# TensorE's warm-up as two fp32 products of 496 columns instead of seven of 128, in a cross-attention kernel on 8 cores

## The chip, the cores and the metric

The kernel runs on the 8 cores of one Trainium2 chip, in two dies of four cores (0 to 3, 4 to 7). Each core takes one batch element, and the cores exchange nothing. The metric is the device time in microseconds (us) of the slowest core, lower is better. TensorE is PE in the profile, VectorE is DVE, ScalarE is ACT, GpSimd is POOL, SyncE is SP.

## The reference

Per batch element, with x and the context (`x_2`) both of 512 channels by 1024 positions (an input of 8 x 512 x 1024 each, fp32):

```
g_x     = (g_w x_2 + g_b)^T                 # positions x 256
theta_x = (theta_w x + theta_b)^T           # positions x 256
phi_x   = phi_w x_2 + phi_b                 # 256 x positions
W  = theta_x phi_x / 1024
y  = (W g_x)^T
wy = w_w y + w_b
wy = bn_gamma * (wy - bn_mean) * rsqrt(bn_var + 1e-5) + bn_beta
return wy + x
```

There is no softmax, so the products can be taken in another order: the kernel forms S = Z Z^T of the context (512 x 512) first, then T (S with phi), M (g with T), L (M with w), and last the output from L and theta.

## The kernel before

All products of data are made on TensorE in a split form: each fp32 operand is kept as a high part (rounded by ScalarE, type fp32r) and a low part (the remainder, made by VectorE), and a product is three passes, high by high, high by low, low by high.

The order on every engine is written out by hand; semaphores alone join the engines. TensorE's program is:

1. The warm-up, `WARM_UP` = 7 fp32 products of a constant 128x128 of ones with itself into bank 7 (L670 and L671). They wait for nothing that is loaded, their result is read by nobody, and bank 7 is first used for data later, by `theta(0)`, whose first product starts the bank afresh. Each fp32 product shows in the trace as two MATMUL and two LDWEIGHTS records.
2. The Gram products of S: the context comes in eight chunks of 128 positions (`ZT`, 256 KB each), and for the first six (`BY_CHUNK`) TensorE does `gram_high` (L612), `gram_low` (L616) and `gram_by_low` (L620), each for four block rows, chunk by chunk; the last two chunks go row by row. Ahead of chunk 0 stands `pe.wait_ge(z_first_rounded, 2)`: ScalarE (L265) and VectorE (L406) each round one half of chunk 0 once its load has landed. Later chunks wait for `z_rounded`, `z_split` and `z_doubled`.
3. Four theta products (L643), mirrored blocks by transposes (L628, L634), T (L607), M (L607), L (L732) and nine output tiles (L607), which VectorE finishes (L485) and the SP and ACT queues store.

SP's queue issues the loads in one order: the eight chunks, then weights and x. The first engine work on a core begins about 1.1 us after the span's start; the load of chunk 0 is issued then as well, so that warm-up and load run side by side.

Of the kernel before, what the change touches and what calls it, by code (L numbers as in the profile page):

```python
# [17 lines left out]
P = 128  # L18
# [6 lines left out]
def xattn(nc, x, ctxT, theta_wT, phi_wT, g_wT, w_wT, columns, phi_b_rows, out):  # L25
    f32 = mybir.dt.float32
# [8 lines left out]
    IB = CI // P  # L35
    HB = CB // 2
    BW = P + 2
    WARM_UP = 7
    BY_CHUNK = 6


# [41 lines left out]
    with ExitStack() as ctx:  # L83
# [47 lines left out]
        bank = [ctx.enter_context(nc.psum_tensor(f"bank{i}", [P, BANK], f32)) for i in range(BANKS)]  # L131
# [33 lines left out]
        WEIGHTS = [(thetaT, thetaTp, theta_w_loaded), (gT, gTp, g_loaded), (wT, wTp, w_loaded)]  # L165
        PHI_HALF = [slice(k * HB, (k + 1) * HB) for k in range(2)]
        one = nc.const_aps.tensor(1.0, (P, P), f32)

        def z_blocks(n):
            return ZT[:, n, :].rearrange("p (a c) -> p a c", c=P)  # L170
# [49 lines left out]
        def _(sp):  # L220
            def load_weights(which, source):
                whole, _, loaded = WEIGHTS[which]
                sp.dma_start(whole[:, :, :], source).then_inc(loaded, 16)
# [39 lines left out]
        def _(act):  # L263
# [6 lines left out]
            def round_weights(which):  # L270
                whole, (high, _), loaded = WEIGHTS[which]
                nc.scalar.copy(high[:, :, :], whole[:, :, :])._wait_ge(loaded, 16).then_inc(w_rounded, 1)
# [327 lines left out]
        def _(pe):  # L600
# [67 lines left out]


            for n in range(WARM_UP):  # L670
                nc.tensor.matmul(bank[7][:, 0:P], one, one, start=True, stop=True)  # L671

# [38 lines left out]
            for part in (HIGH, LOW):  # L713
                mm = nc.tensor.matmul(bank[PHI_SUM_BANK][:, 0:CI], ones_r[:, :], phi_sum_p[part][:, :],  # L714
                                      start=(part == HIGH), stop=(part == LOW))
# [12 lines left out]
            for a in range(IB):  # L728
                pe.wait_ge(m_split, a + 1)
                for m in range(IB):  # L730
                    for q, (s, v) in enumerate(PASSES):
                        mm = nc.tensor.matmul(bank[L_BANK[m]][:, :], Mp[s][:, a, m * P:(m + 1) * P], wTp[v][:, a, :],  # L732
                                              start=(a == 0 and q == 0), stop=(a == IB - 1 and q == len(PASSES) - 1))
# [14 lines left out]
def build(arrays, out_shape):  # L748
    nc = bass.Bass("TRN2", target_bir_lowering=False)  # L749
    args = [nc.dram_tensor(f"{name}_dram", a.shape, mybir.dt.from_np(a.dtype), kind="ExternalInput").ap()  # L750
            for name, a in arrays.items()]
    args.append(nc.dram_tensor("out_dram", out_shape, mybir.dt.float32, kind="ExternalOutput").ap())
    xattn(nc, *args)
    return nc
# [38 lines left out]
```

## Time and profile before

| what | value |
|---|---|
| time, median of 3 runs | 63.67 us (63.53 to 63.8) |
| profiled execution, span of the slowest core (core 5) | 56.5 us; the eight cores 55.7 to 56.5 us |
| what lies around the span, median time less that span | 63.67 - 56.5 = 7.2 us |
| TensorE busy | 52.5 us, 93% |
| VectorE, ScalarE, GpSimd busy | 38.4 us (68%), 29.4 us (52%), 1.9 us (3%) |
| warm-up on core 5 | 14 MATMUL records, 1.11 to 4.44 us |
| mean granted TensorE clock | 0.999 to 1.000 on all cores |

The span runs from the first to the last instruction of one core in one profiled execution. The profile gives that execution's span and no device time of its own, so what lies around the span is worked out against the median. The page describes the slowest core; any view can be had for another core. A MATMUL's duration runs from its start to the modelled end of its result, so durations of neighbours overlap, and the distance between two starts is what one costs in a stream. The granted clock is what the throttle's records say; they begin only some us into the span, so at the start the durations of like instructions tell the clock.

### The profile page before, as it was taken

The page shows a single profiled execution, that of the slowest core. Times are in us where ns is not written, and L with a number is a line of the kernel's source. Part 1 is how long each engine was busy: PE and PEld are TensorE (multiplying, and loading weights), DVE is VectorE, ACT ScalarE, POOL GpSimd, SP SyncE. Part 2 cuts the span into 40 slices and gives each one's busy share as a digit, 9 for nine tenths or more (in the row PEclk, how much of TensorE's full clock was granted, in tenths as well). Part 3 has the DMA queues.
Part 4 walks back from the last instruction along what each step waited for, and adds up shares of the span by engine and source line. Part 5 has one row for each costly group of instructions (what it writes and reads, how often), then busy time and mean ns, then how long its engine had stood idle before and what let it go on. Part 6 is the DMA issues. An engine that isn't in the chain of part 4 may idle for free.

```text
span 56.5 us, 1000 instructions; the slowest of 8 cores (55.7 to 56.5 us)
## 1 busy us (share of the span) xinstructions
PE 52.5 (93%) x306; PEld 47.9 (85%) x306; DVE 38.4 (68%) x87; ACT 29.4 (52%) x59; POOL 1.9 (3%) x7
## 2 busy tenths in 40 slices
PE   2999999999999999999999999999999999999900
PEld 2998999999999987999988999788888888888900
DVE  0017646999943999979799999770693955555830
ACT  2915048666509999992399994290999000000000
POOL 3100000000000430000000000000000000000000
PEclk9999999999999999999999999999999999999999
DMA  0399989989999997720000000000000045555472
GB/s 0 73 321 139 218 303 337 290 296 321 350 343 318 298 302 276 302 93 0 0 12 6 0 0 0 0 0 0 0 0 0 0 165 206 186 187 196 186 274 97
DMA packets 4613, 8.60 MB, mean 152 GB/s; under 512 B 640, under 2 KB 1024, under 8 KB 4608
## 3 DMA queue, kind: packets, MB, share of 16 engines
q1 hardware_dynamic: 4032, 7.62, 43.0%
q10 hardware_dynamic: 576, 0.92, 4.4%
q8 instruction: 3, 0.05, 0.4%
q14 instruction: 2, 0.02, 0.1%
HBM read 6.43 MB, written 2.10 MB: 151 GB/s over the span
## 4 chain that ended last, share of the span: by engine, by line
PE 93%; DVE 1%; issue 0%
PE bank L607 35%; PE bank L643 20%; PE bank L612 10%; PE bank L620 9%; PE bank L616 8%; PE bank L671 6%; PE bank L732 5%; PE bank L628 1%; DVE ZT L485 1%; PE bank L714 0%; PE bank L634 0%
## 5 line engine op out<-in xcount | busy, mean ns | idle before, releaser
L607 PE MATMUL bank<-Z_high,L_high 128*128 128x512 f32 (+1 forms) x36 | 10.1, 365 | 0.0
L485 DVE SCALAR_TENSOR_TENSOR ZT<-bank,scale,X 128x512 f32<-128x512 f32 (+1 forms) x9 | 6.2, 691 | 3.7 <-PE bank L607 3.7
L612 PE MATMUL bank<-Z_high 128*128 128x390 f32 (+1 forms) x32 | 7.8, 338 | 0.1
L607 PEld LDWEIGHTS bank<-Z_high,L_high 128*128 128x128 f32 x36 | 6.6, 188 | 1.2
L620 PE MATMUL bank<-Z_low,Z_high 128*128 128x384 f32 (+1 forms) x32 | 7.2, 319 | 0.0
L387 DVE TENSOR_TENSOR Z_low<-ZT,Z_high 128x512 fp32r<-128x512 f32 x8 | 5.4, 687 | 1.9 <-ACT Z_high L268 1.7
L607 PE MATMUL bank<-Z_high,L_low 128*128 128x512 f32 (+1 forms) x18 | 6.6, 365 | 0.0
L616 PE MATMUL bank<-Z_high,Z_low 128*128 128x260 f32 x32 | 6.6, 300 | 0.0
L643 PE MATMUL bank<-X_high,thetaT_high 128*128 128x512 f32 x16 | 6.4, 403 | 0.0
L612 PEld LDWEIGHTS bank<-Z_high 128*128 128x128 f32 x32 | 6.0, 205 | 0.4 <-issue 0.4
L643 PE MATMUL bank<-X_low,thetaT_high 128*128 128x512 f32 x16 | 6.3, 392 | 0.0
L643 PE MATMUL bank<-X_high,thetaT_low 128*128 128x512 f32 x16 | 6.3, 391 | 0.0
L620 PEld LDWEIGHTS bank<-Z_low,Z_high 128*128 128x128 f32 x32 | 5.8, 201 | 0.0
L268 ACT CAST Z_high<-ZT 128x512 fp32r<-128x512 f32 x7 | 4.2, 620 | 3.0 <-DMA ZT<-ctxT_dram 2.9
L387 DVE TENSOR_TENSOR X_low<-X,X_high 128x512 fp32r<-128x512 f32 x8 | 5.3, 686 | 0.1
L323 ACT ACTIVATE X<-X,shift 128x512 f32<-128x512 f32 x8 | 5.3, 718 | 0.0
L616 PEld LDWEIGHTS bank<-Z_high,Z_low 128*128 128x128 f32 x32 | 5.2, 207 | 0.0
L279 ACT CAST X_high<-X 128x512 fp32r<-128x512 f32 x8 | 4.8, 626 | 0.1
L607 PE MATMUL bank<-phiT_high,S_low 128*128 128x256 f32 x16 | 4.5, 283 | 0.0
L607 PE MATMUL bank<-phiT_high,S_high 128*128 128x256 f32 x16 | 4.5, 282 | 0.0
L607 PE MATMUL bank<-phiT_low,S_high 128*128 128x256 f32 x16 | 4.5, 282 | 0.0
L671 PE MATMUL bank<-const-float32-1.0 128*128 128x128 f32 x14 | 3.3, 430 | 1.1 <-PEq L749 1.1
(85 smaller groups left out, 92.5 us busy)
## 6 DMA issues: line engine op xcount, KB each, us to landing
ZT<-ctxT_dram SPq DMA_DIRECT2D x8, 256.0 KB, 5.8
X<-x_dram SPq DMA_DIRECT2D x8, 256.0 KB, 9.6
out_dram<-ZT SPq DMA_DIRECT2D x4, 256.0 KB, 2.2
out_dram<-ZT ACTq DMA_DIRECT2D x3, 256.0 KB, 2.1
thetaT<-theta_wT_dram SPq DMA_DIRECT2D x1, 512.0 KB, 7.9
phiT<-phi_wT_dram SPq DMA_DIRECT2D x2, 256.0 KB, 9.2
gT<-g_wT_dram SPq DMA_DIRECT2D x1, 512.0 KB, 10.0
wT<-w_wT_dram SPq DMA_DIRECT2D x1, 512.0 KB, 11.9
```

The lines of the kernel that those rows point to most:

```text
L268: nc.scalar.copy(Z_high[:, n, :, 0:P], z_blocks(n))._wait_ge(z_loaded[n], 16).then_inc(z_rounded, 1)
L279: nc.scalar.copy(Xp[HIGH][:, j, part], X[:, j, part])._wait_ge(x_loaded[j][n // CB], 16).then_inc(x_rounded, 1)
L323: nc.scalar.activation(X[:, j, part], X[:, j, part], ACT.Identity, bias=shift[:, j:j + 1]).then_inc(x_shifted, 1)
L387: return nc.vector.tensor_tensor(dst, whole, high.bitcast(f32), ALU.subtract)
L485: nc.vector.scalar_tensor_tensor(out=stage[:, j, start:start + size], in0=bank[OUT_BANK[n]][:, 0:size], scalar=scale[:, j:j + 1], in1=X[:, ...
L607: last = nc.tensor.matmul(dst, stationary(s), moving(m), start=(n == 0 and q == 0), stop=(n == len(blocks) - 1 and q == len(PASSES) - 1))
L612: nc.tensor.matmul(s_bank(i), Z_high[:, n, i, 0:P], Z_high[:, n, S_BLOCKS[i], :], start=(n == 0), stop=False)
L616: nc.tensor.matmul(s_bank(i)[:, THIRD_AT[i], :], Z_low[:, n, LOW_AT[i], :], Z_high[:, n, THIRD_PASS[i], :], start=False, stop=False)
L620: mm = nc.tensor.matmul(s_bank(i)[:, :, 0:P], Z_high[:, n, i, 0:P], Z_low[:, n, LOW_OF_ROW[i], :], start=False, stop=(n == NB - 1))
L643: mm = nc.tensor.matmul(bank[THETA_BANK[n]][:, :], thetaTp[s][:, j, m * P:(m + 1) * P], Xp[v][:, j, part], start=(j == 0 and q == 0), stop ...
L671: nc.tensor.matmul(bank[7][:, 0:P], one, one, start=True, stop=True)
L732: mm = nc.tensor.matmul(bank[L_BANK[m]][:, :], Mp[s][:, a, m * P:(m + 1) * P], wTp[v][:, a, :], start=(a == 0 and q == 0), stop=(a == IB - ...
```

## The change

The warm-up's number of products goes from 7 to 2 and the columns of each from 128 to 496. A second view of the constant ones, 128 x 496, is the moving operand; the stationary operand stays the 128 x 128 view. Nothing else is touched: the same bank, the same place at the head of TensorE's program, no wait added or taken away.

```diff
-    WARM_UP = 7
+    WARM_UP, WARM_COLUMNS = 2, 496
...
         one = nc.const_aps.tensor(1.0, (P, P), f32)
+        one_wide = nc.const_aps.tensor(1.0, (P, WARM_COLUMNS), f32)
...
             for n in range(WARM_UP):
-                nc.tensor.matmul(bank[7][:, 0:P], one, one, start=True, stop=True)
+                nc.tensor.matmul(bank[7][:, 0:WARM_COLUMNS], one, one_wide, start=True, stop=True)
```

## Rows read from the trace of the kernel before

**Rows 1.** The page, slowest core: busy time by engine, then shares of the last-ending chain.

```profile
PE 52.5 (93%) x306; PEld 47.9 (85%) x306; DVE 38.4 (68%) x87; ACT 29.4 (52%) x59; POOL 1.9 (3%) x7
...
PE 93%; DVE 1%; issue 0%
```

**Rows 2.** Spans of the cores, with the mean granted clock.

```profile
core 0: 56.2 us, clock 1.000
...
core 3: 55.7 us, clock 1.000
core 4: 56.3 us, clock 1.000
core 5: 56.5 us, clock 1.000
core 6: 55.7 us, clock 1.000
core 7: 55.7 us, clock 0.999
```

**Rows 3.** The waits of TensorE, core 5: total, times, longest.

```profile
PE bank L671 <- PEq L749: 1.1, 1, 1.1
```

**Rows 4.** The warm-up's line, core 5: durations min/median/max, first and last start.

```profile
L671 PE MATMUL bank<-const-float32-1.0 x14: 421/421/553, 1.1 to 4.0; 128*128 128x128 f32 x14
```

**Rows 5.** TensorE's timeline on core 5: start, length, records (from several stretches).

```profile
1.11 0.55 PE L671 MATMUL bank<-const-float32-1.0 128*128 128x128 f32 x1 [1.11 <-PEq L749]
...
3.37 0.63 PE L671 MATMUL bank<-const-float32-1.0 128*128 128x128 f32 x2
...
4.01 0.42 PE L671 MATMUL bank<-const-float32-1.0 128*128 128x128 f32 x1
4.53 0.99 PE L612 MATMUL bank<-Z_high 128*128 128x390 f32 x2
```

**Rows 6.** Chain that ended last, core 5, from the start: start, length, what.

```profile
4.43 0.10 issue
4.53 1.42 PE bank L612 x4
5.96 0.87 PE bank L616 x4
6.82 0.82 PE bank L620 x4
7.64 0.59 PE bank L612 x4
8.23 0.48 PE bank L616 x4
8.71 0.58 PE bank L620 x4
```

**Rows 7.** Timeline around the first Gram product, core 5.

```profile
3.98 0.41 ACT L265 CAST Z_high<-ZT 128x256 fp32r<-128x256 f32 x1 [1.24 <-DMA ZT<-ctxT_dram]
...
4.50 0.29 PEld L612 LDWEIGHTS bank<-Z_high 128*128 128x128 f32 x1 [0.37 <-issue]
```

**Rows 8.** The same around the first Gram product, core 0.

```profile
3.77 0.41 ACT L265 CAST Z_high<-ZT 128x256 fp32r<-128x256 f32 x1 [1.03 <-DMA ZT<-ctxT_dram]
...
4.32 1.43 PE L612 MATMUL bank<-Z_high 128*128 128x390 f32 x4
```

**Rows 9.** The same, core 6.

```profile
3.62 0.41 ACT L265 CAST Z_high<-ZT 128x256 fp32r<-128x256 f32 x1 [0.87 <-DMA ZT<-ctxT_dram]
...
4.17 1.20 PE L612 MATMUL bank<-Z_high 128*128 128x390 f32 x4
```

**Rows 10.** Chain that ended last, core 7, from chunk 0's rounding on.

```profile
4.18 0.41 ACT Z_high L265
...
4.74 0.83 PE bank L612 x4
5.56 0.69 PE bank L616 x4
6.25 0.58 PE bank L620 x4
6.83 0.60 PE bank L612 x4
```

**Rows 11.** Durations of the first L616 products: core 5, then core 6.

```profile
L616 PE MATMUL bank<-Z_high,Z_low x3: 420/420/420, 5.8 to 6.2; 128*128 128x260 f32 x3
...
L616 PE MATMUL bank<-Z_high,Z_low x4: 282/284/286, 5.2 to 5.6; 128*128 128x260 f32 x4
```

## The prediction

> **What bounds the kernel.** The page comes first. TensorE is busy for 93% of the slowest core's span, and the chain that ended last is 93% TensorE [rows 1]. The view of waits then says where it ever stood still: on core 5 its one entry is the 1.1 us ahead of its first instruction [rows 3]. So on that core everything from the warm-up to the last output tile is one stream, and a delay at its head is a delay of its end, unless the clock gives part of it back. The spans of the cores are the second thing to read: 55.7 to 56.5 us for the same program on like data, and core 5 decides [rows 2].
>
> Where does this difference come from? Read the start of the chain. On core 5 chunk 0 of the Gram products takes 1.42 + 0.87 + 0.82 = 3.11 us, and chunk 1, the same twelve products, 0.59 + 0.48 + 0.58 = 1.65 us [rows 6]. The first L616 products last 420 ns on core 5 and 284 ns on core 6 at nearly the same time [rows 11]. They have one shape, 260 columns, and a stream of them is 0.87 / 4 = 0.22 us apart on core 5 in chunk 0 and 0.48 / 4 = 0.12 in chunk 1, which is 260 columns at 1.2 and at about 2.4 GHz [rows 6]. So I read the difference as the clock: core 5 runs its first chunk at 1.2 GHz and the next at 2.4 GHz, core 6 is at 2.4 GHz by 5.2 us, and core 7 had its first Gram products at 4.74 us already fast (0.83 us for four against 1.42) [rows 10]. All three had the same warm-up from 1.1 us on. The clock's rise thus falls at a different moment on each core, with nothing different in what TensorE did before it. On core 5 the slow stretch costs 3.11 - 1.65 = 1.46 us.
>
> **The warm-up removed.** 14 MATMUL records, the first at 1.11 us and the last at 4.01 us [rows 5]. In the stream two starts are (0.63 - 0.42) = 0.21 us apart, since two records from 3.37 us on last 0.63 us together and one lasts 0.42 [rows 4, 5]. That is 256 column times at 1.2 GHz, 213 ns, two for each of the 128 columns. Thirteen such distances are 2.77 us, and the first start lies (4.01 - 1.11) - 2.77 = 0.13 us further from the second. The last product holds the array until about 4.01 + 0.21 = 4.22 us; its result follows at 4.43 us.
>
> **The warm-up added.** Two fp32 products should again be two records each, so 4 records of 496 columns. No row shows an fp32 product that wide. Scaled by columns, one costs 496 x 2 / 1.2 GHz = 827 ns. The last starts at 1.11 + 0.13 + 3 x 0.827 = 3.72 us and holds the array until 4.55 us, its result follows at 3.72 + 0.83 + 0.21 = 4.76 us. In columns the warm-up grows from 7 x 128 = 896 to 2 x 496 = 992, by 11%, and it ends 0.33 us later. Twenty records of TensorE (10 MATMUL, 10 LDWEIGHTS) go; they lay within the stream and cost nothing beyond it.
>
> **What the later end delays.** The first Gram product also needs chunk 0, rounded. On core 5 ScalarE ends that at 3.98 + 0.41 = 4.39 us, the weight load follows at 4.50 and the product at 4.53 [rows 5, 7]. The new warm-up frees the array at 4.55, so the delay is 0.02 us. On core 0, whose chunk was rounded at 4.18 us, the product moves from 4.32 to 4.55, by 0.23 [rows 8]; on core 6 from 4.17 by 0.38, the most of all eight [rows 9]; on core 7 (4.74) the load of the chunk hides the longer warm-up altogether [rows 10]. The eight first starts lie at 4.17, 4.28, 4.32, 4.47, 4.53, 4.60, 4.74 and 4.83 us, of which [rows 5], [rows 8], [rows 9] and [rows 10] show four. The mean of the eight delays is (0.38 + 0.27 + 0.23 + 0.08 + 0.02) / 8 = 0.12 us.
>
> **What a delay costs.** If the clock rises when it would have risen anyway, the delay is taken from the slow stretch: work that would have run at 1.2 GHz then runs at 2.4 GHz, and half of the delay comes back. That is 0.01 us on core 5, 0.12 on core 0 (56.2 + 0.12 = 56.3, still behind core 5) and 0.06 on the mean. Since the clock's rise moves from core to core, another core may be the slowest next time, so I take the mean: +0.06 us.
>
> **Bounds of that sum.** Above: if the Gram product can't start under the warm-up's tail, and has to wait for the result at 4.76 us, core 5 is delayed by 0.23 us and core 0 by 0.44, which is +0.12 and +0.22 after the half that comes back. Core 6 speaks against it: its Gram product started at 4.17 us, ahead of the last small product's result at 4.43. Below: the first Gram product is followed by the second 0.99 - 0.53 = 0.46 us later (the second record's own 0.53 us taken from the pair's 0.99 [rows 5]), where 390 columns at 1.2 GHz make 0.33; its weight load began only 0.03 us ahead of it [rows 7]. Under a longer warm-up this weight load can lie beside the last warm-up product, which would give 0.13 us of slow time back, 0.07 in the end. So the term lies between -0.07 and +0.22 us; I take +0.06, which is nearer the middle, and neither end is 0.5% (0.32 us).
>
> One rule can be set against rows here. The slow stretch costs core 5 1.46 us, or 2.3% of 63.67 [rows 6]. The Trainium skill, TensorE: Matmul & The Clock Gate, section Part 1: The HAM clock gate (the "warmup" mystery), puts the penalty of the ramp below 1% of a typical kernel and says that the number of slow products varies from run to run of one kernel. By that figure the clock's share in any change here would be under 0.64 us; the rows allow twice as much and more. That the moment varies, the trace bears out (4.74 us already fast on core 7, beyond 6 us still slow on core 5).
>
> **No change of the clock's rise (forecast, 0.73).** The sum against the profiled execution: 56.5 + 0.06 = 56.6 us of span, with the 7.2 us around it 63.7 us. Its own range: bounds -0.07 and +0.22 around the median give 63.6 to 63.9; the three runs shown already lie 0.14 below and 0.13 above theirs, by the moments of the clock alone; together 63.45 to 63.98.
>
> **Rival 1, the clock rises sooner (0.12).** Between the small products' last (array free at 4.22 us) and the Gram products there is a hole of 0.31 us on core 5 and 0.52 on core 7. The new warm-up closes it to nothing on core 5 and to 0.19 on core 7. If the late rise on core 5 came from that hole, or from breaks between many short products, the change would bring core 5 to where core 6 is: fast by 5.2 us in place of somewhere beyond 6.8 us, so at least 1.6 us less at 1.2 GHz, 0.8 us in the span. The slowest core would then be near 55.8, and the time 63.0 us. For it: the slow cores have a hole. Against it, and heavier: core 7 has the longest hole of the three named and the earliest rise, and core 6, with hardly a hole, isn't the first. The Trainium skill, same page, section Why this matters for your kernels, asks that TensorE be kept busy without a break ahead of the work that counts; the longer warm-up comes nearer to that. By that rule the time would be this rival's 63.0 us, and the order of cores 5, 6 and 7 doesn't bear it out.
>
> **Rival 2, slower: the clock rises later (0.08).** Four long records with four weight loads keep the array's clock down where fourteen short ones, with as many weight loads, brought it up. Then a core would do one more chunk of Gram at 1.2 GHz, 3.11 in place of 1.65 us: +1.46 us, 65.1 us. It decides as soon as the slowest core gets 0.64 us more of slow time (half of it, 0.32, is 0.5%). Against it: in a stream both forms feed a column in every column time, by the distances above.
>
> **Rival 3, slower: the wide product costs more than its columns (0.07).** The warm-up would have to end 0.64 us after core 5's data, at 5.17 us, before it counts. From 1.24 us on, four records would then take 0.98 us each in place of 0.83. If they took twice the time, the warm-up would end at 1.24 + 4 x 1.65 = 7.8 us; all Gram work ahead of the clock's rise, 2.7 us on core 5, would be put off, worth 1.3 us, and what is past the rise fully: up to 65.3 us. Against it: the distance on L671 is two column times per column to within the reading, and the 260 columns of L616 take no more than 260 column times [rows 6].
>
> **How the numbers follow.** A measurement of this kernel tells about 0.5% from no change, 63.35 to 63.99 us. The forecast lies wholly within it and has 0.73; faster is rival 1, 0.12; slower are rivals 2 and 3, 0.15. The range of 8 in 10 takes the forecast's own and reaches into the near ends of the rivals, a part of the cores only having an earlier or later rise: 63.3 to 64.1 us. The likeliest time is 63.7 us.
>
> **What the changed trace would show.** L671 with 4 records, about 0.83 us apart, the last starting near 3.72 us: this tests the price. The first L612 never before about 4.5 us, at 4.53 to 4.83 where chunk 0 lands late: this tests the delay. The distance from the first L612 to the second, 0.33 or 0.46 us: the lower bound. The first L616 products 420 ns on some cores and 284 on others, chunk 0 still 3.1 us long on the slowest: that the clock's rise stays where it was. Spans again spread over about 0.8 us. The prediction is wrong if all cores show chunk 0 fast, or if one shows chunk 1 slow.

## The result and the profile after

The changed kernel took 64.78 us (median of 5 runs, 64.58 to 65.03), the kernel before beside it 63.53 us (5 runs, 63.38 to 63.8). The ratio is 1.0184, 95% interval 1.015 to 1.0218: 1.25 us slower, where I had forecast no change. The ratio leaves out executions in which the cores of a die were disturbed.

The spans of the cores of the changed kernel, with the mean granted clock:

```profile
core 0: 61.9 us, clock 0.853
...
core 3: 62.6 us, clock 0.842
core 4: 61.3 us, clock 0.843
core 5: 61.8 us, clock 0.842
```

All cores sit near 62 us, against 55.7 to 56.5 in [rows 2]. That is not the change. The granted clock stands at 0.84 and not at 1.00, and a view of core 3 by stretches (us; busy time and records of TensorE, its weight loads, VectorE, ScalarE, GpSimd; then the granted clock, DMA share, GB/s) shows where it falls:

```profile
5.50:9.50 4.00, 4.00 (x32) 4.00 (x31) 2.76 (x6) 1.91 (x4) 0.00 (x0) 1.00 0.90 265
10.00:20.00 10.00, 10.00 (x65) 9.93 (x64) 7.98 (x21) 6.66 (x15) 0.23 (x1) 0.81 0.99 313
20.00:58.00 38.00, 38.00 (x189) 33.44 (x188) 25.37 (x54) 18.67 (x37) 0.91 (x1) 0.81 0.21 76
```

From about 10 us to the end the clock is at 0.81. The profiled execution of the kernel before never was there [rows 2], but its span of 56.5 us doesn't fit its own timed runs either. In 94 later executions of it on four chips, each with a time and spans of its own, the time less the longest span was 1.48 to 1.66 us. A time of 63.5 us therefore means a longest span near 62.0 us. So I read the kernel before as held near 0.84 too while it was timed, and the page that I predicted from as a luckier execution. One of the 94 shows the same directly: it took 63.47 us with two cores at a clock of 0.84, their spans 61.9 and 61.7 us. For the runs beside the change it is inferred: their spans were not kept. So the two profiles can be compared by stretch where the clock is equal, and not by span.

**The warm-up.** The line on core 3 (durations min/median/max, first and last start), then TensorE's timeline on core 0:

```profile
L672 PE MATMUL bank<-const-float32-1.0 x4: 1034/1034/1164, 1.1 to 3.7; 128*128 128x496 f32 x4
```

```profile
2.89 1.86 PE L672 MATMUL bank<-const-float32-1.0 128*128 128x496 f32 x2
4.27 1.56 PE L613 MATMUL bank<-Z_high 128*128 128x390 f32 x4
```

Four records; the pair from 2.89 us lasts 1.86, one 1.03, so they are 0.83 us apart, and the last ends at 4.75 us. In [rows 4, 5] there were fourteen, 0.21 apart, ending at 4.43. The first Gram product now carries a start ahead of the last warm-up product's end.

**The clock's rise.** The chain at the start, core 0, and then core 4:

```profile
4.75 1.08 PE bank L613 x4
5.83 0.87 PE bank L617 x4
6.70 0.92 PE bank L621 x4
7.62 0.60 PE bank L613 x4
```

```profile
4.70 0.63 PE bank L613 x4
5.33 0.68 PE bank L617 x4
6.00 0.59 PE bank L621 x4
```

Core 0 does chunk 0 at the slow level (0.87 us for four L617), as core 5 did in [rows 6]; core 4 is fast from its first products, as core 7 was in [rows 10]. The rise still moves from core to core.

**The end.** Up to here nothing costs 1.25 us. What differs lies in queue q8, of kind "instruction". Its line on the page of the kernel before (core 5), then on that of the changed kernel (core 0; packets, MB, share of 16 engines):

```profile
q8 instruction: 3, 0.05, 0.4%
...
q8 instruction: 2, 0.03, 0.2%
```

A view of the DMA on core 5 of the kernel before, 47 to 50 us, has the third of these packets of 16 KB in it:

```profile
q8 instruction: 1, 0.02, 2.8%
```

In the changed kernel core 4 has no instruction packet from 40 us to its span's end at 61.3. It comes behind the span; the same view for 61 to 65 us:

```profile
DMA packets 1, 0.02 MB, mean 4 GB/s; under 512 B 0, under 2 KB 0, under 8 KB 0
...
q8 instruction: 1, 0.02, 1.8%
```

On core 3 it falls between the two, 59.5 to 62.6 us, on top of the last store (last row: KB, us from issue to landing):

```profile
q8 instruction: 1, 0.02, 1.8%
...
out_dram<-ZT SPq DMA_DIRECT2D x1, 128.0 KB, 3.0
```

The same store on core 4:

```profile
out_dram<-ZT SPq DMA_DIRECT2D x1, 128.0 KB, 1.8
```

The last store lands 1.2 us later on core 3, and core 3 has the longest span, 62.6 us, though its last matmul starts at 58.41 us, ahead of core 5's at 58.85. An instruction fetch that lay at 48 us, with 5 us of TensorE work still to come, now lies at or behind the end. On cores 2 and 5 of the changed kernel no third packet is recorded at all. The five timed executions of the changed kernel:

```
time           65.03  64.58  64.61  64.78  65.00
longest span   62.6   62.6   62.2   62.2   63.5
difference      2.43   1.98   2.41   2.58   1.50
```

Four of the five differences are above anything that the kernel before showed in 94. In the fifth, core 1 has the longest span, 63.5 us, 1.2 above the next core; its last store is not on record.

### The profile page after: what moved, and what is told of

The parts are those of the page before. It is cut to its first block, busy times and chain, and to the rows that moved or that the text cites. A ratio compares the mean times of both kernels' runs of the same rounds, so it can differ in the third digit from the quotient of the medians.

```text
span 61.9 us, 980 instructions; the slowest of 8 cores (61.1 to 62.6 us)
## 1 busy us (share of the span) xinstructions
PE 58.2 (94%) x296; PEld 51.3 (83%) x296; DVE 38.8 (63%) x87; ACT 29.9 (48%) x59; POOL 1.9 (3%) x7
## 4 chain that ended last, share of the span: by engine, by line
PE 94%; DVE 1%; issue 0%
PE bank L608 36%; PE bank L644 20%; PE bank L613 9%; PE bank L621 9%; PE bank L617 7%; PE bank L672 6%; PE bank L733 5%; PE bank L629 1%; DVE ZT L486 1%; PE bank L715 0%; PE bank L635 0%
## 5 line engine op out<-in xcount | busy, mean ns | idle before, releaser
L608 PE MATMUL bank<-Z_high,L_high 128*128 128x512 f32 (+1 forms) x36 | 11.4, 404 | 0.0
L608 PEld LDWEIGHTS bank<-Z_high,L_high 128*128 128x128 f32 x36 | 7.6, 219 | 1.3
L621 PE MATMUL bank<-Z_low,Z_high 128*128 128x384 f32 (+1 forms) x32 | 7.7, 336 | 0.0
L608 PE MATMUL bank<-Z_high,L_low 128*128 128x512 f32 (+1 forms) x18 | 7.3, 404 | 0.0
L644 PE MATMUL bank<-X_high,thetaT_high 128*128 128x512 f32 x16 | 7.1, 446 | 0.0
L644 PE MATMUL bank<-X_low,thetaT_high 128*128 128x512 f32 x16 | 6.9, 433 | 0.0
L644 PE MATMUL bank<-X_high,thetaT_low 128*128 128x512 f32 x16 | 6.9, 433 | 0.0
L617 PE MATMUL bank<-Z_high,Z_low 128*128 128x260 f32 x32 | 6.8, 309 | 0.0
L621 PEld LDWEIGHTS bank<-Z_low,Z_high 128*128 128x128 f32 x32 | 6.3, 218 | 0.0
L617 PEld LDWEIGHTS bank<-Z_high,Z_low 128*128 128x128 f32 x32 | 5.6, 218 | 0.0
L672 PE MATMUL bank<-const-float32-1.0 128*128 128x496 f32 x4 | 3.6, 1064 | 1.1 <-PEq L750 1.1
```

Source lines behind the costliest of these rows:

```text
L608: last = nc.tensor.matmul(dst, stationary(s), moving(m), start=(n == 0 and q == 0), stop=(n == len(blocks) - 1 and q == len(PASSES) - 1))
L617: nc.tensor.matmul(s_bank(i)[:, THIRD_AT[i], :], Z_low[:, n, LOW_AT[i], :], Z_high[:, n, THIRD_PASS[i], :], start=False, stop=False)
L621: mm = nc.tensor.matmul(s_bank(i)[:, :, 0:P], Z_high[:, n, i, 0:P], Z_low[:, n, LOW_OF_ROW[i], :], start=False, stop=(n == NB - 1))
L644: mm = nc.tensor.matmul(bank[THETA_BANK[n]][:, :], thetaTp[s][:, j, m * P:(m + 1) * P], Xp[v][:, j, part], start=(j == 0 and q == 0), stop ...
L672: nc.tensor.matmul(bank[7][:, 0:WARM_COLUMNS], one, one_wide, start=True, stop=True)
```

## The experiments

The first run asks only whether the lower clock level comes with the change (theory A) or belongs to both kernels (theory B). The others set causes against each other. Theory W: the wide or the longer warm-up itself costs, through the clock or the later start. Theory L is its variant in which the length alone counts. Theory I, formed after the first four runs: TensorE's program is 20 records shorter (10 MATMUL, 10 LDWEIGHTS), and this moves its last instruction fetch from under the work to the end. "Late end" below is an execution whose time less longest span is above 1.66 us. "Late core" is one 1.2 us or more above the median core of its execution, after 37 us per unit of mean granted clock are taken off (a core at 0.843 has 61.8 us, one at 1.00 has 56.0). The four groups ran on four chips, whose clocks differ, so only kernels of one group are compared.

**First group (chip with clocks of 0.91 to 0.95; before 61.28 us, 11 executions).** The kernel before against itself:

```diff
 (no edit)
```

> The kernel before, unchanged, beside itself, to read the clock and the spans of its own timed runs. Theory A (the change brings on a second clock level, 0.81, that the kernel before never meets): all cores at a clock near 1.00, spans near 56 us, time 63.5 us. Theory B (both kernels meet that level, and the profile of before merely shows a run without it): some runs have cores near 0.84 with spans of 61 to 62 us, and the time is 63.5 us all the same.

It gave 60.97 us (8 executions), cores at 0.90 to 0.95, longest spans 58.4 to 59.7, time less span 1.50 to 1.62. The lower clock level belongs to the kernel before as well, as theory B has it. This chip also puts a bound on what can be told here: the same kernel differs from itself by 0.3 us.

```diff
-    WARM_UP, WARM_COLUMNS = 2, 496
+    WARM_UP, WARM_COLUMNS = 2, 448
```

> Warm-up of two fp32 products of 448 columns: 896 columns, as many as seven of 128, in the wide form. Theory W (the form: few wide products instead of many narrow ones changes the clock): as slow as 2 x 496, near 64.7 us, cores near 0.84. Theory L (the length: the warm-up ends 0.33 us later, or has 11% more columns): as the kernel before, 63.5 us, cores as in the kernel before.

61.61 us (11 executions), 0.33 above the kernel before, hardly more than the bound just given. Clocks as in the kernel before, so the clock part of theory W falls. But time less span ran from 1.53 to 2.73 us, with 7 of 11 late ends. Its program is as short as that of 2 x 496.

```diff
-    WARM_UP, WARM_COLUMNS = 2, 496
+    WARM_UP, WARM_COLUMNS = 7, 142
```

> Warm-up of seven fp32 products of 142 columns: 994 columns, as many as 2 x 496, in the form of the kernel before. Theory W (the form decides): 63.5 us, clocks as in the kernel before. Theory L (length decides): near 64.7 us, cores near 0.84.

61.17 us (8), time less span 1.51 to 1.64, no late end, no late core. Theory L falls: the full length costs nothing.

```diff
-    WARM_UP, WARM_COLUMNS = 2, 496
+    WARM_UP, WARM_COLUMNS = 8, 128
```

> Warm-up of eight fp32 products of 128 columns, 1024 columns: one more of the same. Theory W (the form decides): 63.5 to 63.7 us, clocks as in the kernel before. Theory L (length decides): 64.7 us or more, cores near 0.84.

61.07 us (8), 1.51 to 1.59, no late end, no late core. Again theory L falls. Nothing followed the warm-up's length or columns. The late ends came with the shorter program, but so far also with the wide form; the next group parts the two.

**Second group (0.94 to 0.96; before 59.68 us, 35 executions).**

> The changed kernel itself, beside its variants. Theory I (instructions): TensorE's program is 20 records shorter, so its last block of instructions is fetched only when the work is over, and the kernel's end waits for it: time less longest core span varies between 1.5 and 2.7 us, where the kernel before has 1.55 each time. Theory W (the wide warm-up itself costs, through the clock or the later start): the longest span grows by 0.5 us or more against the kernel before, and time less span is as before.

The changed kernel: 59.88 us (13), ratio 1.0016 (0.9965 to 1.0067), 5 late ends of 13, up to 2.00 us. Here the change is not told from none in its median.

```diff
-            pe.wait_ge(ones_columns_made, 1)
+            for _ in range(20):
+                pe.wait_ge(ones_columns_made, 1)
```

> The changed warm-up of 2 x 496, with one of TensorE's waits, on a semaphore long since reached, written twenty times in place of once behind the warm-up: TensorE's program is about as long as in the kernel before (one record shorter), and no array work is added. Theory I: time less span back at 1.55 us in every run, the last instruction fetch at 49 to 51 us, time as the kernel before within 0.1 us. Theory W: no better than 2 x 496.

59.48 us (12), ratio 0.9954 (0.9903 to 1.0005), time less span 1.48 to 1.56, no late end, no late core. The warm-up is that of the change to the column; only the length of TensorE's program is as before. The last fetch is back at 49 to 51 us on all eight cores.

The opposite: the kernel before with its 7 x 128, and twenty waits left out that repeat what TensorE has already passed.

```diff
+            class Once:
+                seen, left = {}, 20
+                def wait_ge(self, sem, value):
+                    if self.left and self.seen.get(id(sem), 0) >= value:
+                        self.left -= 1
+                        return
...
+                    tensor.wait_ge(sem, value)
+            pe = Once()
```

> The kernel before with its warm-up of 7 x 128 untouched, and twenty of TensorE's waits left out that repeat one it has already passed (same semaphore, same or lower value): its program is as long as that of the changed kernel. Theory I: time less span varies between 1.5 and 2.7 us as with 2 x 496, the last instruction fetch falls behind the work; the median is 0.3 to 0.6 us above the kernel before. Theory W: as the kernel before.

60.45 us (12), ratio 1.0045 (0.9991 to 1.0098), 2 late ends of 12 (1.72 and 1.97), and 10 late cores of 96. Core 1 of the profiled execution shows what a late core can be, in the DMA view of 55 to 59.6 us:

```profile
q8 instruction: 1, 0.02, 1.9%
...
out_dram<-ZT SPq DMA_DIRECT2D x1, 128.0 KB, 3.5
```

It is the picture of core 3 above, in a kernel whose warm-up was not touched: the fetch meets the last store, which takes 3.5 us where others take 1.8. Core 6 of the same execution shows it too (packet at 57.6 us, store of 3.2 us). The interval of the ratio just reaches 1, so the time alone would not prove it; the place of the packet does. Both kinds of twenty instructions that were taken away, products and waits, moved it.

```diff
-    WARM_UP, WARM_COLUMNS = 2, 496
+    WARM_UP, WARM_COLUMNS = 4, 248
```

> Warm-up of four fp32 products of 248 columns: 992 columns as in 2 x 496, in 8 records more of TensorE's program (4 MATMUL, 4 LDWEIGHTS) than that and 12 fewer than before. Theory I: eight records bring the last fetch back under the work, if what matters is the place of a block's end, and time less span is 1.55 us; if the length acts gradually, it lies between. Theory W: close to 2 x 496.

59.9 us (12), ratio 1.0039 (0.9993 to 1.0084), 7 late ends of 12. Eight records more don't bring the fetch back; I had expected that they might. Nineteen do. The packet, where one is recorded, stands at 58.0 to 59.4 us with eight more and at 48.8 to 50.8 us with nineteen, while nineteen beyond the kernel before (below) move it only to 46 to 48. So there is an edge, between 8 and 19 instructions above the changed kernel's program.

**Third group (0.94 to 0.97; before 59.5 us, 19 executions).**

> The changed kernel once more, for the size of the effect. Theory I (TensorE's program ends just short of an instruction fetch, so that the fetch falls at the kernel's end): in several of its executions the time less the longest span is 1.7 us or more, or the last store lands 1.2 us late; median 0.1 to 1.2 us above the kernel before. Theory W (the longer warm-up delays the Gram products): longest span up by 0.06 to 0.2 us, time less span 1.55.

The changed kernel: 60.5 us (6), ratio 1.0101 (0.9987 to 1.0215), 3 late ends of 6, up to 2.90 us.

> 2 x 496 with twenty waits that cost nothing, in place of one, behind the warm-up, once more. Theory I: time less span 1.5 to 1.65 us in every run, the last instruction fetch at 48 to 51 us, median at or below the kernel before. Theory W: 0.06 to 0.2 us above it or more.

59.42 us (13), ratio 1.0014 (0.997 to 1.0058), 1.50 to 1.64, no late end, no late core. Core 3, DMA view of 48 to 52 us:

```profile
q8 instruction: 1, 0.02, 1.4%
```

The next puts the twenty waits behind the last output product:

```diff
+            for _ in range(20):
+                pe.wait_ge(ones_columns_made, 1)
```

> 2 x 496 with twenty further waits of TensorE, all on a semaphore long since reached, behind its last output product. Theory I: the program's length counts and not the place of the added records, since the sequencer runs ahead of the array; last instruction fetch at 48 to 52 us and time less span 1.55 us, as with the waits at the head. If it matters that the records stand at the head (the warm-up's own cover): like 2 x 496.

60.36 us (7), ratio 1.016 (1.0089 to 1.0231): the clearest loss among the experiments, and not what I expected. No late end (1.50 to 1.64), but longer spans, 56.6 to 58.6 us where the same warm-up with waits at the head had 57.1 to 57.7. The fetch comes at 52 to 54 us and meets the last stores. The two on core 7:

```profile
out_dram<-ZT ACTq DMA_DIRECT2D x1, 128.0 KB, 2.7
out_dram<-ZT SPq DMA_DIRECT2D x1, 128.0 KB, 2.7
```

and the same two with the waits at the head:

```profile
out_dram<-ZT ACTq DMA_DIRECT2D x1, 128.0 KB, 2.1
out_dram<-ZT SPq DMA_DIRECT2D x1, 128.0 KB, 2.1
```

On cores 4, 5 and 7 the SP store takes 2.6 to 2.7 us, on the other five 1.8 to 2.2. That is some 0.6 us of the 1.0 between the medians of the longest spans (58.8 and 57.8 us). The rest is not located, why a program of the same length has its fetch some 3 us later stays open, and a cost of twenty waits at that place by themselves was not tested. So the program's length alone doesn't tell the cost; where the fetch lands does for most of it: at 46 to 51 us it is covered, at 52 to 54 it stands beside longer last stores on three cores of eight, and at 55 to 60 it meets the last store.

The kernel before with nineteen waits more:

```diff
-            pe.wait_ge(ones_columns_made, 1)
+            for _ in range(20):
+                pe.wait_ge(ones_columns_made, 1)
```

> The kernel before with nineteen waits more behind the warm-up. Theory I: the last fetch only moves a little ahead, from 48 to 50 us to 43 to 49, time and time less span as in the kernel before. If any change of the program's length costs: slower by 0.3 us or more.

59.67 us (6), 1.51 to 1.65, no late end; the last fetch at 46 to 48 us. As expected: a fetch further under the work costs nothing.

**Fourth group (a chip at full clock, 0.99 to 1.00; before 58.3 us, 29 executions).** Open was how the fetch's cost and a gain of the longer warm-up share the result.

> The changed kernel a third time. Theory I (late instruction fetch): in 3 or 4 of 10 executions the time less the longest span is 1.7 us or more; median above the kernel before by 0.1 to 1.2 us. Theory W: time less span 1.55, longest span up by 0.06 to 0.2.

58.25 us (12), ratio 0.9999 (0.996 to 1.0039), 5 late ends of 12, up to 1.91. The profiled execution has the fetch on the last store on two of its cores, at 55.2 us on core 0 and 55.5 us on core 6. Spans, then the last SP store on core 6, then on core 7:

```profile
core 0: 57.8 us, clock 0.999
...
core 6: 58.2 us, clock 1.000
core 7: 56.2 us, clock 1.000
```

```profile
out_dram<-ZT SPq DMA_DIRECT2D x1, 128.0 KB, 3.5
...
out_dram<-ZT SPq DMA_DIRECT2D x1, 128.0 KB, 1.8
```

1.7 of the 2.0 us between these two cores are that store.

> Seven products of 142 columns, the length of 2 x 496 with the program length of the kernel before. If the longer warm-up by itself keeps every core from a late rise of the clock (a core 1.2 us or more above its fellows, 7 of 100 cores in the kernel before): no such core in any execution, and the mean over all executions 0.3 to 0.6 us below that of the kernel before, the median 0 to 0.3 below. If the warm-up's length gives nothing: such cores as often as before, mean equal.

58.13 us (12), ratio 1.0032 (0.9989 to 1.0074), no late end, 3 late cores of 96. The gain that I expected did not show on this chip.

> 2 x 496 with the program length restored, a third time. Theory I: time less span 1.5 to 1.65 us throughout; if the longer warm-up prevents late rises of the clock, again no core 1.2 us above its fellows, mean 0.3 to 0.6 us below the kernel before, equal to seven of 142 within 0.15 us. Theory W: above the kernel before.

58.05 us (12), ratio 1.0001 (0.9957 to 1.0046), 1.50 to 1.59, no late end, 1 late core of 96; mean 58.25 against 58.56 us of the kernel before (58.38 without its one execution of 63.47).

**All together.** Programs short by 12 or 20 of TensorE's instructions: 29 late ends in 66 executions, 19 of them above 1.75 us (the five executions of the result not counted). All others, the kernel before among them: none in 180. That settles for the part outside the span that the program's length is the cause.

The profiled executions say how the fetch takes part. DMA windows of 0.2 us place its packet. In the changed kernel's own one (time less longest span 1.98 us) it lies 1.6 to 1.8 us behind the end of its core's span; with 4 x 248 and with 2 x 496 in the third group (2.01 and 1.86 us) up to 1.5 and 1.6 us behind; in the three others that have it behind the span (1.56, 1.61 and 1.56 us) only 0.8 to 1.1 us behind. So a packet behind the span is not enough for a late end; the three late ones are those with a packet over 1.1 us behind. This rests on six executions.

Inside the span the link is closer. The kept profiles have 17 x 8 = 136 cores. On five the last packet lies in the last 2 to 3 us of the span (core 3 of the changed kernel, cores 1 and 6 with twenty waits fewer, cores 0 and 6 of 2 x 496 in the fourth group), and these five have the last SP stores of 3.0 to 3.5 us. None of the other 131 is above 2.7 us, and without the waits at the end none above 2.2.

There may also be a gain, and it is not shown. Late cores: 46 of 864 with 7 x 128 (the kernel before, itself, and with 19 waits more), 4 of 520 with a longer warm-up and the fetch in its place (7 x 142 and 2 x 496 with waits at the head, twice and three times, and 8 x 128). On the chip at full clock there is little of it: 6 of 232 against 4 of 192. One trace shows a kind of it, core 5 of the kernel with twenty waits fewer; its chain from chunk 0's rounding on:

```profile
4.43 0.41 ACT Z_high L265
...
4.98 1.42 PE bank L624 x4
6.40 0.87 PE bank L628 x4
7.27 1.07 PE bank L632 x4
8.34 1.09 PE bank L624 x4
9.42 0.87 PE bank L628 x4
10.29 0.69 PE bank L632 x4
```

Chunk 0 landed late, the array had stood still since the warm-up's end, and chunk 1 still ran at the slow level (0.87 us for four L628): the clock rose beyond 10 us. The longer warm-up leaves less of this hole. That this is why it has fewer late cores is argued from one trace. Its means over all executions are 0.3 to 0.6 us below those of the kernel before on the first three chips. On the fourth they are 58.36 and 58.25 us against 58.56, but the one execution of 63.47 us makes that difference: without it the kernel before has 58.38. None of the four ratios on record (0.9954, 1.0014, 1.0032, 1.0001) is clear of 1. No version beats the kernel before.

## Why the prediction failed, by its steps

- *The price of the warm-up added* (0.83 us a record, last start 3.72, result at 4.76) was right to 0.01 us, though no row had such a product.
- *The later start of the Gram products.* The record on core 0 starts at 4.27 us, before the 4.5 that I set as the earliest; but the four products of its chunk take 1.08 us from 4.75, where core 5 took 1.42 from 4.53 [rows 6]. By the distances the array was free no sooner than 4.55, so the weight load lay beside the warm-up's last product, as in my lower bound. The net +0.06 us, a ratio of 1.001, is too small to be told: with the program's length restored the ratios are 0.9954, 1.0014 and 1.0001. The last two intervals hold 1.001, and the first ends at 1.0005, just below it.
- *No change of the clock's rise* was right for the executions compared. Rivals 2 and 3 didn't come; of rival 1 there may be a trace in the rarer late cores, which is not shown.
- *"Twenty records of TensorE ... go; they lay within the stream and cost nothing beyond it"* is the step that failed. They cost no array time, true. They are also instructions, and an engine's program is fetched in blocks by DMA. The page that I read had the rows for it, queue q8 "instruction" with 3 packets; I priced twenty instructions as durations only. The changed kernel's page, of core 0, has 2. The Trainium skill, Runtime: NRT & Kernel Launch, section Instruction fetch mechanics, says that an engine's instruction memory is refilled in blocks of 16 KiB, 256 instructions, by the sequencer's own DMA queue, and calls the cost mostly hidden. The packets of 16 KB agree; hidden it was at 48 us, and at the end up to 1.35 us more lay outside the span (2.90 - 1.55), or the last store took 1.2 to 1.7 us longer.
- *"The 7.2 us around it"* was wrong in kind. What lies around a span is 1.5 to 1.6 us; the rest of my 7.2 was another clock. It didn't enter the difference, yet it should have told me that the profile and the times came from different conditions.
- *The size.* The means of the five executions each are 64.80 and 63.57 us, 1.23 apart. Of that, 2.18 - 1.54 = 0.64 is the excess outside the span. The other 0.6 is in the longest span: 62.62 us on the mean, against 62.0 inferred for the kernel before. In the profiled execution 0.4 of it is core 3, which stands that much above the next core by its store. For the other executions no store is on record, so what makes up their longer spans stays open. So does why the same change costs 0.0 to 1.0 us on the other chips (medians), with 5 of 13, 3 of 6 and 5 of 12 late ends in place of 4 of 5. The packet lay 1.6 to 1.8 us behind the span at a clock of 0.84 and 0.8 to 1.6 us behind it at 0.94 to 1.00; that a slower clock at the end makes the fetch later would be a reason, but it was only argued.
- *Two sums.* The upper end of the forecast's own range adds up to 63.89 + 0.13 = 64.02 us and not 63.98, just outside the 63.99 that was called no change. Rival 3 at its worst adds up to 63.67 + 1.3 + 0.6 = 65.6 us and not 65.3. Neither decides anything here.

## What to carry to other kernels

Count the instructions that an edit adds or removes, not only their time: find the engine's last instruction packet in the DMA queues, and see whether the edit can push it out from under the work into the last stores or behind the end. Take the time less the longest span from one and the same execution before building a sum on it. When an edit slows a kernel and no stretch of it got longer, look at the tail of single cores.

## What the runs showed that I had not expected

- The granted clock has a level of 0.81. It came 11 to 15 us into the span on three of the four chips of the experiments and went again, and 9 to 14 us into it in the changed kernel's own profile, where it stayed to the end. On the fourth chip 28 of 29 executions of the same kernel ran with all eight cores at 0.99 to 1.00; in the other one two cores ran at 0.84, with spans of 61.9 and 61.7 us, and the time was 63.47 us. The Trainium skill, TensorE: Matmul & The Clock Gate, section Part 1: The HAM clock gate (the "warmup" mystery), gives 13/16 as a limit for a whole die once three of its cores run dense matmuls. The level agrees; the fourth chip, with eight busy cores at full clock, does not. Nor does the whole die always go together: in one execution of the changed kernel core 1 had 1.00 beside 0.83 to 0.84 on cores 0, 2 and 3.
- A store of 128 KB with one 16 KB instruction packet beside it landed after 3.0 to 3.5 us in place of 1.8, on all five cores where the two met.
